# Attention with whole rows of scaled scores in SBUF, exponents in parts of 2048, and the PV sum kept in PSUM

## The edit

VectorE reads each score tile once: it writes the scores, scaled by the negated softmax scale, to SBUF in f32 and keeps a running minimum of the row in the same instruction. When the last unit of a row of blocks is through, ScalarE makes the exponents of the whole row from SBUF, with one final bias, in parts of up to 2048. So there are no correction factors and no merges: the products with V of a row add up in one PSUM bank, and VectorE, no longer GpSimd, divides them. Transposes take parts of 2048; the buffers for exponents go from five of 1024 to two of 2048, those for transposed ones from seven of 1024 to three of 2048, and the lag from six units to four parts. Scores have two PSUM tiles of 1024 and the pieces, now 512 wide and 20 to a head, two banks of their own. The up-projection's weights have one buffer, loaded in three portions. The sign in stage one makes the scale negative.

```diff
-LAG = 6
-NP, NPT, NS = 5, 7, 3
+LAG = 4
+NSC, NP, NPT = 4, 2, 3
...
-                        newton(sqc, scq[:, c * 4:(c + 1) * 4], SCALE)
+                        newton(sqc, scq[:, c * 4:(c + 1) * 4], -SCALE)
...
-        wup = [sbb(f"wup{i}", [128, 20 * 128], BF16) for i in range(2)]
...
+        wup = sbb("wup_s", [128, 20 * 128], BF16)
+        wup_in = {kind: sem(f"b_w{kind}_in") for kind in "qkv"}
...
-            pp = [sb(f"pp{i}", [128, 1024], BF16) for i in range(NP)]
-            pt = [sb(f"pt{i}", [128, 1024], BF16) for i in range(NPT)]
+            sc = [sb(f"sc{i}", [128, 2048], F32) for i in range(NSC)]
+            pp = [sb(f"pp{i}", [128, 2048], BF16) for i in range(NP)]
+            pt = [sb(f"pt{i}", [128, 2048], BF16) for i in range(NPT)]
...
+            ot = sb("ot", [128, OWN], BF16)
             bia = [sb(f"bia{i}", [128, 1], F32) for i in range(8)]
...
+            linv = [sb(f"linv{i}", [128, 1], F32) for i in range(2)]
+            ps_s = [ps(f"ps_s{i}", [128, 1024], F32) for i in range(2)]
+            ps_p = [ps(f"ps_p{i}", [128, 512], F32) for i in range(2)]
             ps_o = [ps(f"ps_o{i}", [128, 512], F32) for i in range(2)]
...
+            PARTS = []
             for h in range(NH):
-                for oi, i in enumerate(BORDER):
+                for i in BORDER:
                     ns = i // 4 + 1
...
+                    us = [(s_, 512 if s_ < ns - 1 else 128 * (i % 4 + 1)) for s_ in range(ns)]
+                    for a in range(0, ns, 2):
+                        PARTS.append((h, i, us[a:a + 2], a == 0, a + 2 >= ns))
...
+            for n, part in enumerate(PARTS):
+                for k in range(len(part[2])):
+                    UNIT[n, k] = len(UNIT)
...
+            for n, part in enumerate(PARTS):
+                row += part[3]
+                ROW[n] = row
...
             PIECES = []
-            for c in range(2):
-                PIECES += [("q", 2 * c), ("k", 2 * c), ("k", 2 * c + 4), ("v", 2 * c), ("v", 2 * c + 4)]
+            for c in range(4):
+                PIECES += [("q", c), ("k", c), ("k", c + 4), ("v", c), ("v", c + 4)]
...
             def steps():
                 ev = [("piece", 0, k) for k in range(NPC)]
...
+                free = sum(cols(n) for n in range(LAG + 1))
+                whole = sum(cols(n) for n in range(PER_H))
+                for n in range(NPARTS + LAG):
+                    if n < NPARTS:
+                        h = PARTS[n][0]
+                        if n % PER_H == 0:
+                            seen, given = 0, 0
+                        for k in range(len(PARTS[n][2])):
+                            ev.append(("S", n, k))
+                            seen += 2 * PARTS[n][2][k][1]
+                            if k == len(PARTS[n][2]) - 1 and n >= LAG:
+                                ev.append(("PV", n - LAG))
+                            while h + 1 < NH and given < (seen - free) * NPC // (whole - free):
+                                ev.append(("piece", h + 1, given))
+                                given += 1
+                    else:
                         ev.append(("PV", n - LAG))
-                    if n < NU and UNITS[n][0] + 1 < NH:
-                        ev += [("piece", UNITS[n][0] + 1, k) for k in AT.get(n % PER_H, [])]
                 return ev
             EVB = steps()
...
+                    g.wait_ge(o_set, (h + 1) * NB)
+                    g.wait_ge(o_out, 16 * h)
...
+                for n in range(NPARTS):
+                    g.wait_ge(exp_done, n + 1)
+                    g.wait_ge(pv_done, n - NPT + 1)
+                    e.dma_start_transpose(out=r3(pt[n % NPT][:, 0:cols(n)], cols(n) // 128),
+                                          in_=pp[n % NP][:, 0:cols(n)]).then_inc(p_in[n % NPT], 16)
+                    if n % PER_H == LAG + 2 and n >= PER_H:
+                        turn_o(n // PER_H - 1)
+                turn_o(NH - 1)
+                e.wait_ge(ot_in, 16 * NH)
...
+                def load_w(h):
+                    for kind, (a, b) in (("q", (1024, 2560)), ("k", (0, 512)), ("v", (512, 1024))):
+                        g.wait_ge(piece_done, (h - 1) * NPC + LASTP[kind] + 1)
+                        e.dma_start(out=wup[:, a:b], in_=wup_d[h * 128:(h + 1) * 128, a:b]).then_inc(wup_in[kind], 16)
...
+                        kind, c = PIECES[k]
+                        m = h * NPC + k
+                        g.wait_ge(wup_in[kind], 16 * (h + 1))
+                        g.wait_ge(copied, m - 1)
+                        bk = ps_p[m % 2]
+                        if kind == "q":
+                            for r in range(NRQ):
+                                mm = e.matmul(bk[:], wup[:, (8 + r) * 128:(9 + r) * 128],
+                                              qraw[:, r * OWN + c * 512:r * OWN + (c + 1) * 512],
+                                              start=(r == 0), stop=(r == NRQ - 1))
+                        elif kind == "k":
+                            for r in range(NRKV):
+                                mm = e.matmul(bk[:], wup[:, r * 128:(r + 1) * 128],
+                                              kvcn[:, r * S + c * 512:r * S + (c + 1) * 512],
+                                              start=(r == 0), stop=(r == NRKV - 1))
+                        else:
+                            for u in range(4):
                                 for r in range(NRKV):
-                                    mm = e.matmul(bk, W[:, r * 128:(r + 1) * 128],
-                                                  kvcn[:, r * S + c * 512:r * S + (c + 1) * 512],
+                                    k0 = r * S + (c * 4 + u) * 128
+                                    mm = e.matmul(bk[:, u * 128:(u + 1) * 128], kvcn[:, k0:k0 + 128],
+                                                  wup[:, (4 + r) * 128:(5 + r) * 128],
                                                   start=(r == 0), stop=(r == NRKV - 1))
...
                         mm.then_inc(piece_done, 1)
                     elif e_[0] == "S":
...
+                        _, n, k = e_
+                        h, i, units, first, last = PARTS[n]
+                        s_, w = units[k]
+                        j = UNIT[n, k]
                         if n % PER_H == 0:
-                            g.wait_ge(act_done, COPIED[h, NPC - 1])
+                            g.wait_ge(copied, (h + 1) * NPC)
                             g.wait_ge(qp_in[h % 2], 32 * (h // 2 + 1))
                             g.wait_ge(pads_set, 4)
...
+                        g.wait_ge(sc_set, j - 1)
+                        P = r3(ps_s[j % 2][:], 2)
+                        diag = last and k == len(units) - 1
...
-                        g.wait_ge(merged, n - 1)
-                        nt = w // 128
+                        if first:
+                            g.wait_ge(o_set, ROW[n] - 1)
                         V = r3(vv[h % 2][:], 32)
...
+                        tiles = [z * NB + s_ * 4 + u for s_, w in units for z in range(2) for u in range(w // 128)]
+                        for j, kt in enumerate(tiles):
+                            mm = e.matmul(ps_o[ROW[n] % 2][:, 0:129], pt[n % NPT][:, j * 128:(j + 1) * 128],
+                                          V[:, kt, 0:129], start=(first and j == 0),
+                                          stop=(last and j == len(tiles) - 1))
...
                     if e_[0] == "S":
+                        _, n, k = e_
+                        h, i, units, first, last = PARTS[n]
+                        w = units[k][1]
+                        j = UNIT[n, k]
+                        if k == 0:
+                            g.wait_ge(exp_done, n - NSC + 1)
+                        more = not (first and k == 0)
+                        if more:
+                            g.wait_ge(sc_set, j)
+                        e.tensor_scalar(r3(sc[n % NSC][:, k * 1024:k * 1024 + 2 * w], 2),
+                                        r3(ps_s[j % 2][:], 2)[:, :, 0:w], scq[:, i:i + 1],
+                                        bia[(j - 1) % 8][:] if more else None, ALU.mult, ALU.min,
+                                        accum_out=bia[j % 8][:])._wait_ge(sc_done, j + 1).then_inc(sc_set, 1)
+                    elif e_[0] == "PV" and PARTS[e_[1]][4]:
                         n = e_[1]
...
+                        h, i = PARTS[n][:2]
+                        row = ROW[n]
+                        if row % NB == 0:
+                            g.wait_ge(ot_in, 16 * (h - 1))
+                        O = ps_o[row % 2]
+                        g.wait_ge(o_set, row - 1)
+                        e.reciprocal(linv[row % 2][:], O[:, 128:129])._wait_ge(pv_done, n + 1).then_inc(inv_set, 1)
+                        e.tensor_scalar(ost[h % 2][:, i * 128:(i + 1) * 128], O[:, 0:128], linv[row % 2][:], None,
+                                        ALU.mult, ALU.bypass)._wait_ge(inv_set, row + 1).then_inc(o_set, 1)
```

(122 more changed lines are left out.)

65 lines of the change are left out of this document (5 added, 60 removed).

## What the kernel has to compute

```python
xn = layernorm(x)                                   # x: (4, 4096, 2048)
q_c, kv_c = rms_norm(xn @ wq_down.T), rms_norm(xn @ wkv_down.T)   # ranks 1536, 512
q = concat(q_c @ wq_up.T, rope(q_c @ wq_rope.T))    # 16 heads, 128 + 64
k = concat(k_nope(kv_c), rope(xn @ wk_rope.T));  v = v(kv_c)      # 128 + 64, 128
scores = einsum('bhqd,bhkd->bhqk', q, k) / sqrt(192)              # causal mask
s = einsum('bhqk,bkhd->bqhd', softmax(scores), v) @ wo.T
g = silu(((silu(xn @ gate.T * gate_s) * (xn @ up.T * up_s)) @ down.T) * down_s)
out = x + s * g
```

## Where the time went without the edit

| | us |
|---|---|
| time, median of 3 runs | 4254.91 (4243.8 to 4519.18) |
| the profiled execution: its time / its span | 4243.12 / 4241.6 |
| busy in the span: TensorE, VectorE, ScalarE, GpSimd | 3700.4, 1479.6, 1188.0, 536.3 |
| DMA engines, mean GB/s over the span | 134 |
| TensorE busy in the five stretches of 100 us from 1100 | 89.5, 89.2, 90.1, 87.8, 86.7 |
| VectorE in the same five | 73.2, 74.1, 76.9, 73.9, 74.0 |

### One profiled run, no edit

One profiled execution on the slowest core, in us unless ns is written; L12 is line 12 of the kernel. 1 busy time (PEld: TensorE's weight loads), 2 busy tenths in 40 slices (PEclk: granted clock), 3 DMA queues, 4 the chain that ended last, 5 costly groups with the idle time before them and its releaser, 6 DMA issues.

```text
span 4241.6 us, 60554 instructions; the slowest of 8 cores (4190.5 to 4241.6 us)
## 1 busy us (share of the span) xinstructions
PE 3700.4 (87%) x22128; PEld 1890.2 (45%) x22128; DVE 1479.6 (35%) x3106; ACT 1188.0 (28%) x1591; POOL 536.3 (13%) x743
## 2 busy tenths in 40 slices
PE   0787678878889888888599999997999999999898
PEld 0333334555555555555344444443444444444343
DVE  1444434767777777678401111000001111100000
ACT  1222203656666666567301000000000101000000
POOL 0221122111111111111111111000000000000001
PEclk9898889999999999999899999998999999999999
DMA  9544453887888888877887787865554444436554
GB/s 187 133 116 126 123 135 64 127 111 127 128 136 130 128 126 142 117 130 131 172 126 118 125 135 122 183 192 203 180 179 110 75 75 80 76 79 190 184 185 141
DMA packets 783216, 566.77 MB, mean 134 GB/s; under 512 B 689744, under 2 KB 698192, under 8 KB 773072
## 3 DMA queue, kind: packets, MB, share of 16 engines
q1 hardware_dynamic: 711840, 318.04, 36.6%
q0 software_dynamic: 42288, 171.46, 23.1%
q10 hardware_dynamic: 28800, 73.41, 5.8%
HBM read 499.34 MB, written 73.40 MB: 135 GB/s over the span
## 4 chain that ended last, share of the span: by engine, by line
PE 64%; DVE 14%; DMA 13%; issue 5%; ACT 3%; SPq 1%; POOL 0%; DVEq 0%; ACTq 0%; POOLq 0%
PE bk L1065 26%; PE bk L1080 13%; DVE nmx L888 9%; PE bk L1098 5%; PE ps_s L821 4%; DMA pt<-pp 3%; PE ps_mm L361 3%; DMA dw<-d 2%; DMA xt<-xn 2%; PE ps_kv L361 2%; DMA uw<-upP 2%; PE ps_r L606 2%; PE ps_s L851 2%; PE ps_s L854 2%; PE ps_s L833 2%
## 5 line engine op out<-in xcount | busy, mean ns | idle before, releaser
L927 ACT ACTIVATE pp<-ps_s,bia,scq 128x1024 bf16<-128x1024 f32 (+3 forms) x640 | 686.2, 1075 | 363.6 <-DVE bia L891 161.9
L888 DVE TENSOR_REDUCE nmx<-ps_s 128x1 f32<-128x1024 f32 (+3 forms) x640 | 676.5, 1057 | 310.8 <-PE ps_s L854 195.9
L1065 PE MATMUL bk<-xc,gw 128*128 128x512 bf16 x2816 | 645.2, 383 | 49.6 <-DMA uw<-upP 46.2
L1080 PE MATMUL bk<-dw,hdn 128*128 128x512 bf16 x2816 | 619.0, 382 | 47.0 <-DMA dw<-d 45.5
L1065 PE MATMUL bk<-xc,uw 128*128 128x512 bf16 x2816 | 636.5, 379 | 0.0
L1116 DVE SCALAR_TENSOR_TENSOR hdn<-bk,us_s,sg 128x512 bf16<-128x512 f32 x176 | 131.9, 751 | 1143.1 <-PE bk L1065 1060.1
L1065 PEld LDWEIGHTS bk<-xc,gw 128*128 128x128 bf16 x2816 | 276.8, 99 | 390.8 <-issue 66.0
L1080 PEld LDWEIGHTS bk<-dw,hdn 128*128 128x128 bf16 x2816 | 276.2, 98 | 387.9 <-issue 63.3
L1151 ACT ACTIVATE sg<-bk,gs_s 128x512 f32<-128x512 f32 x176 | 120.8, 687 | 1111.2 <-PE bk L1065 1065.5
L1065 PEld LDWEIGHTS bk<-xc,uw 128*128 128x128 bf16 x2816 | 275.5, 98 | 332.3
L871 PE MATMUL ps_o<-vv,pt 128*128 128x129 bf16 x4352 | 358.8, 221 | 72.0 <-DMA pt<-pp 67.4
(11 more groups left out here) (100 smaller groups left out, 2734.6 us busy)
## 6 DMA issues: line engine op xcount, KB each, us to landing
dw<-d SPq DMA_DIRECT2D x176, 512.0 KB, 4.8
gw<-gateP POOLq DMA_DIRECT2D x88, 512.0 KB, 6.4
uw<-upP POOLq DMA_DIRECT2D x88, 512.0 KB, 9.0
xb<-xk ACTq DMA_DIRECT2D x32, 1024.0 KB, 6.0
wo_s<-wo SPq DMA_DIRECT2D x16, 2048.0 KB, 9.0
d<-downP POOLq DMA_DIRECT2D x44, 512.0 KB, 12.2
xo<-xk ACTq DMA_DIRECT2D x64, 256.0 KB, 4.5
out<-xo ACTq DMA_DIRECT2D x64, 256.0 KB, 5.9
```

Of the source, the lines that this page charges most:

```text
L888: e.tensor_reduce(nmx[n % 8][:], r3(buf(e_)[:], 2)[:, :, 0:w], AX.XY, ALU.max, negate=True)._wait_ge(sc_done, n + 1).then_inc(max_set, 1)
L927: e.activation(r3(pp[n % NP][:, 0:2 * w], 2), r3(buf(e_)[:], 2)[:, :, 0:w], AF.Exp, bias=bia[n % 8][:], scale=scq[:, i:i + 1])._wait_ge(bi ...
L1065: mm = e.matmul(bk[pr * 2 + z][:], W[u_i % 2][:, dc * 128:(dc + 1) * 128], xc[hf][:, dc * 512:(dc + 1) * 512], start=(dc == 0), stop=(dc = ...
L1080: mm = e.matmul(bk[tt][:], hdn[:, ic * 1024 + hf * 512 + tt * 128: ic * 1024 + hf * 512 + (tt + 1) * 128], dw[q % 3][:, (ic % 4) * 512:(ic ...
```

## Measured

New time over old: 1.0224, so slower.

The changed kernel takes 4359.07 us in the median of 4 runs (4342.88 to 4695.04), the kernel before 4265.65 in the runs beside it: a ratio of 1.0224, 95% interval 1.0146 to 1.0301. It is slower, by 2.2%, within the range that was forecast and above its centre; whether it is slower by more than 2% the interval leaves open.

What follows compares the result with a forecast made beforehand. The prediction took the transposes' two buffers of exponents as the new limit: 100 us gained from score-buffer waits, against 50 lost at heads and 75 from transposes, about 25 us lost, so 4280 us, range 4140 to 4400.

Steps and rivals of the forecast that it cites:

- this ring: Attention's buffers of exponents under transpose, taken as the new limit: only two parts of 2048, exponent n waits for transpose n-2.
- the ring's pace: Attention, two rows of blocks (three parts): 9 to 10.7 us, where TensorE needs about 9.2 and the old kernel takes 10.5.
- 75 us for the transposes: Attention: loss of 75 us from transposes, as exponents wait for one of two buffers whose 2048-column parts land after about 5 us.
- The head's end: Last piece's copy stands behind whole-row exponents, so TensorE idles some 3 us at each of 16 heads, about 50 us.
- slow case: Attention: 2048-column transposes land after 7 us, a pair takes 11.5 us, clock falls in gaps: 4400 us; chance of slower 0.31.
- The ring of score tiles: Attention: TensorE's waits for score buffers that ScalarE empties late, 21.2 us in 500, ideally vanish, some 100 us gained.
- The products with V: Attention: TensorE waited 16.6 us in 500 for transposes of exponents; the forecast loss from transposes was 75 us in all.
- What was off the path: VectorE's pass about 1.22 us, an exponent of 2048 about 2.1 us against 2.4 for two blocks; neither engine binds.

## Afterwards

### Why the prediction was right in its range and off in its centre

**The cause of the loss.** The changed kernel is 2.2% slower (interval 1.5 to 3.0%) because only two buffers of 2048 columns hold exponents that are being transposed, where five of 1024 did. ScalarE waited 190.4 us of 500 for landings, against 25.1. With plain copies in place of the transposes the change costs the same 2.2% (4287 against 4195 us); there, four buffers of exponents, and three instead of four of scaled scores to make room, took it to 4205 us in one execution, which is 82 of the 92 us lost, and the attention stage from 1412 back to 1316 us, where the kernel before with copies had 1321. The prediction named this ring, and its reason, that a part of 2048 would take about 5 us to land where one of 870 columns took 3.2, held: 4.6 us in the median at 2048.

**Where the ring's loss came out: a coupling that the prediction left out.** It stepped the ring's pace as 9 to 10.7 us for two rows of blocks and counted 75 us for the transposes and 50 for the ends of the heads as two separate losses. In the middle of a head two rows did take 10.4 us on average. But the kernel before took 11.4 us there, and with copies two buffers kept nearly the pace of four (9.8 against 9.6 us). The time was lost at the end of each head: from the first exponent of its last two rows to the first of the next head it took 19.9 us, where the kernel before took 9.5. With copies, opening the ring cut the wait there by 61 us over attention and the other waits of TensorE by 14 together.

**The head's end: mis-sized most.** The step was that the last piece of a head, now behind its last scores, costs some 3 us of idle TensorE, 50 us in all. It cost 8.3 us at each of fifteen head ends, 125.7 us in all, since its copy stands on ScalarE behind an exponent that itself waits for the ring. In one such gap of 7.71 us the granted clock fell to 0.50, and TensorE then did 5.2 us of busy time at half rate; all fifteen show it. The prediction had a falling clock only in its slow case. That 3 us would have been right without the ring is shown: with copies and four buffers the wait was 3.3 us, with two 7.6. That the piece order alone isn't the cause was shown too: with the pieces given out early and two buffers kept, the kernel with copies took 4316 us, not faster than the 4269 to 4315 without. With four buffers the same edit took it from 4205 to 4132 us, and the attention stage from 1316 to 1270. So the two costs hide one another: the ring first, the head's end behind it.

**The ring of score tiles: the gain was mis-sized.** The prediction took 100 us for the waits that vanish. They were 100.7 us before and 39.3 after, a gain of 61: VectorE frees the two tiles earlier, but they and the two banks for pieces still hold TensorE at times.

**The products with V: right in kind.** Waits for transposes there grew from 67.4 to 105.8 us over attention, 38 us where the prediction's 75 us for the transposes stood for this and the ring together.

**The sum, and some luck.** The prediction added up to 25 us lost (100 gained, 50 and 75 lost). Its terms measured 61 gained, 124 and 38 lost, which is 101; with the 4 us that the merges no longer hold TensorE up, its waits grew by 97 us. The lower clock added 19 us of busy time, and the stage grew by 114. That the time lies inside a range that reached from 4140 to 4400 us owes something to the term for the transposes, which was twice too large and made up for half of what the head's end was too small by. The most likely outcome by the chances given was a change within 2%; the interval, 1.5 to 3.0%, doesn't decide that.

**What was off the path stayed off it.** VectorE's pass was put at 1.22 us and took 1.28 in a row's first unit, 1.34 in later ones, and 0.08 for reading the minimum; the exponent of 2048 was put at 2.1 us and took 2.00. VectorE's busy time fell from 1480 to 1333 us and ScalarE's from 1188 to 1012, and neither moved the end. The Trainium skill, in "DMA: Bandwidth & Descriptors", section "Anatomy of one DMA — SWDGE (gpsimd) path", puts a DMA's time at a fixed part of about 2 us and a part that grows with the bytes; the section is about the GpSimd path, and here the queue was SyncE's, but the runs agree in shape: 64 KB landed after 2.7 us, 256 KB after 3.0, and in the changed kernel 512 KB after 4.2. So a buffer twice as large is held less than twice as long, and most of a landing is there whatever the size. Under the changed kernel's transposes a buffer of exponents was held for 4.5 us on average by a part of 256 columns and for 7.8 us by one of 2048, from the exponent's start to the landing.

**What the design is worth.** With both costs taken out, the changed kernel with copies took 4132 us in one execution (4127 and 4130 on the slowest core of one die in two more) against 4195 of the kernel before with copies, 1.5% less: the one pass of VectorE, whole-row exponents and sums in PSUM were no mistake, the room for the buffers was taken at the wrong place. That this holds with transposes too wasn't measured, since all variants had copies.

### What to carry to other kernels

Doubling the size of a ring's buffers while halving their number or worse makes the consumer's latency visible. Take the time for which one buffer is held, from the start of the exponent to the landing (here 6.7 us on average over all parts), multiply it by the parts in a stretch of work (three in two rows of blocks), divide by the number of buffers (two: 10.0 us), and compare that with the time the rest needs for the same stretch (9.6 us in the middle of a head, with the ring opened and copies): so close that most unevenness is waited for. The kernel before held each of five buffers for 5.7 us, five units to two rows, which is 5.7 us against 10.7. Do this before looking at busy shares, which all fell here, and count small parts too: one of an eighth of the columns was held more than half as long. And work that an engine in order does for two streams (exponents and piece copies) inherits the longest wait of either; give out what the next stage needs a few steps ahead, and measure such a fix again after the ring is opened, since behind a tighter limit it shows nothing.

### What the runs showed of the hardware

- A DMA copy SBUF to SBUF in rows of 256 bytes landed about as a DMA transpose of the same size did (medians of 3.0 against 3.3 us at 1024 columns in the kernel before, 4.2 against 4.6 us at 2048 in the changed one), but its issue took 0.59 us where the transpose of 1024 columns took 1.2, and the queue's share of the DMA engines was 56.0% for 57.4 MB in 500 us against 71.9% for 55.4 MB. The Trainium skill, "Advanced Engine Details and Errata", section "X-Bar Transpose (TRN2)", has transposes as fast as regular DMAs; by the landing the runs agree, by the engines' share they don't quite.
- A gap of 3.2 us in TensorE's work was followed by 3.7 us at a granted clock of 0.61 in one head's end, a gap of 7.7 us by a stretch of 6 us at 0.50 in another. They cost about 1.5 and 2.6 us on top of the gaps. With four buffers the gaps at the head ends were 3.3 to 3.5 us, and behind six of fifteen the granted clock stayed at 1.00; with two buffers and transposes they were 6.1 to 10.4 us, and it fell behind all fifteen.
- The minimum that VectorE accumulates is read out by an instruction of its own, 83 ns at each of 218 passes in 500 us.
